# GRU tile: products of the sums first, the candidate's state part in a bank of its own, two banks of sums in the last layer

**Profile.** One profiled execution on the slowest core, in us unless ns is written; L12 is line 12 of the kernel. 1 busy time (PEld: TensorE's weight loads), 2 busy tenths in 40 slices (PEclk: granted clock), 3 DMA queues, 4 the chain that ended last, 5 costly groups with the idle time before them and its releaser, 6 DMA issues.

```text
span 930.0 us, 16580 instructions
## 1 busy us (share of the span) xinstructions
PE 886.0 (95%) x5495; PEld 529.4 (57%) x5495; DVE 444.3 (48%) x1164; ACT 290.0 (31%) x609; POOL 75.5 (8%) x244
## 2 busy tenths in 40 slices
PE   2779999999999999999999999999999999999996
PEld 1348777777777865444444544445464455555553
DVE  7956888888887201021112413336253133334345
ACT  3365566666666311011111202222231111222122
POOL 0210111000000025551000000000000000000000
PEclk9989999999999999999999999999999999999999
DMA  6100000000000410000000101111401000000101
GB/s 191 30 2 2 4 22 17 16 16 22 17 16 16 144 32 3 3 3 1 1 0 24 44 14 39 46 46 51 137 20 31 10 25 24 23 23 23 30 28 31
DMA packets 37009, 28.50 MB, mean 31 GB/s; under 512 B 12870, under 2 KB 35554, under 8 KB 36925
## 3 DMA queue, kind: packets, MB, share of 16 engines
q1 hardware_dynamic: 36252, 26.97, 9.6%
q10 hardware_dynamic: 672, 0.41, 0.2%
HBM read 17.56 MB, written 9.81 MB: 29 GB/s over the span
## 4 chain that ended last, share of the span: by engine, by line
PE 92%; DVE 5%; issue 1%; ACT 1%; SPq 0%; DMA 0%; DVEq 0%
PE ps L1233 42%; PE ps L905 12%; PE ps L807 10%; PE ps L642 9%; PE ps L1244 5%; PE ps L646 5%; PE ps L1263 2%; PE ps L886 2%; DVE node_b L914 1%; PE ps L842 1%; PE ps L854 1%; PE ps L874 1%; PE ps L627 1%; PE ps L818 0%; DMA count<-in_dst 0%
## 5 line engine op out<-in xcount | busy, mean ns | idle before, releaser
L1233 PE MATMUL ps<-count,node_b 128*128 128x512 f16 (+3 forms) x1400 | 270.5, 351 | 0.4 <-DVE node_b L1395 0.3
L807 PE MATMUL ps<-node_b 128*128 128x175 f16 x808 | 192.9, 259 | 13.7 <-issue 7.8
L1233 PEld LDWEIGHTS ps<-count,node_b 128*128 128x128 f16 (+2 forms) x1400 | 121.5, 98 | 142.1 <-issue 7.3
L905 PE MATMUL ps<-node_a,count 128*128 128x256 f16 x1050 | 200.7, 277 | 0.2 <-DVE node_a L1026 0.2
L914 DVE TENSOR_TENSOR node_b<-node_b 128x1024 f16<-128x1024 f16 (+2 forms) x303 | 161.7, 587 | 0.0
L1109 ACT ACTIVATE count<-ps 128x500 f32 x202 | 122.8, 608 | 96.7 <-PE ps L807 94.9
L1233 PE MATMUL ps<-count,node_a 128*128 128x512 f16 (+2 forms) x700 | 134.7, 352 | 0.0
L807 PEld LDWEIGHTS ps<-node_b 128*128 128x128 f16 x808 | 79.8, 99 | 62.7 <-issue 28.4
L905 PEld LDWEIGHTS ps<-node_a,count 128*128 128x128 f16 x1050 | 101.1, 100 | 4.2 <-ACT count L1109 0.4
L1233 PEld LDWEIGHTS ps<-count,node_a 128*128 128x128 f16 (+1 forms) x700 | 60.0, 97 | 73.9 <-issue 7.1
L1325 DVE SCALAR_TENSOR_TENSOR work<-ps,dinv,params 128x256 f32<-128x256 f32 (+1 forms) x25 | 12.0, 480 | 125.0 <-PE ps L1244 125.0
(11 more groups left out here) (210 smaller groups left out, 787.9 us busy)
## 6 DMA issues: line engine op xcount, KB each, us to landing
node_a<-in_x SPq DMA_DIRECT2D x4, 768.0 KB, 8.4
table_scratch<-agg SPq DMA_DIRECT2D x21, 128.0 KB, 1.8
node_b<-table_scratch SPq DMA_DIRECT2D x3, 768.0 KB, 6.6
xt<-x_scratch SPq DMA_DIRECT2D x16, 128.0 KB, 2.1
out<-scaled SPq DMA_DIRECT2D x16, 128.0 KB, 1.7
xt<-in_x SPq DMA_DIRECT2D x12, 128.0 KB, 2.0
params<-in_x SPq DMA_DIRECT2D x12, 128.0 KB, 2.0
x_scratch<-xt SPq DMA_DIRECT2D x12, 128.0 KB, 1.7
```

The source lines that it names most:

```text
L807: return PE.matmul(window(s)[:, :, keys], low, key_hot[k][:, j, :, i].rearrange("p (t w) -> p t w", w=SPAN), start=(s == 0 and j == 0), st ...
L905: last = PE.matmul(out_slot(u)[0:m, :], count[:, t, u * P:u * P + m], node_a[:, t, part, :], start=(t == 0 and part == 0), stop=(t == T - ...
L1233: last = PE.matmul(ps[:, b, 0:cols], nodes[0:k, t, part, f * P:(f + 1) * P], count[0:k, t, c * CHUNK:c * CHUNK + cols], start=(n == 0 and ...
```

**Timings so far.**

| what | value |
|---|---|
| time, median of 3 runs | 934.09 us (934.08 to 934.76) |
| the profiled execution's own time | 933.93 us |
| its span in the profile | 930.0 us |
| TensorE busy | 886.0 us, 95% of the span |
| VectorE busy | 444.3 us, 48% |
| ScalarE busy | 290.0 us, 31% |
| TensorE's share of the chain that ended last | 92% |
| granted clock | 0.99 |
| 850 to 880 us: TensorE busy | 30.00 of 30.00 us |
| 905 to 930 us: TensorE busy | 16.63 of 25.00 us |

**Task.**

```python
def _gru_cell(x, h, w_ih, w_hh, b_ih, b_hh):
    gi = x @ w_ih.T + b_ih
    gh = h @ w_hh.T + b_hh
    i_r, i_z, i_n = jnp.split(gi, 3, axis=-1)
    h_r, h_z, h_n = jnp.split(gh, 3, axis=-1)
    r = jax.nn.sigmoid(i_r + h_r)
    z = jax.nn.sigmoid(i_z + h_z)
    n = jnp.tanh(i_n + r * h_n)
    return (1.0 - z) * n + z * h
...
h = jnp.maximum(_layernorm(x, axis=-1), 0.0)
x = x + gcn(h, edge_index, W1, b1, W2, b2, W3, b3)
h = jnp.maximum(_layernorm(x, axis=-1), 0.0)
msg = h[src] + relvectors[edge_type_16]
red = segment_sum(msg, dst)
x = x + _gru_cell(red, h, w_ih, w_hh, b_ih, b_hh)
```

**Change tried.** In a GRU tile TensorE now does the two products of the sums for r and z first, and waits for the transposed state only ahead of the two that use it. Then comes the state part of the candidate, in bank 2 (one for all tiles, so it waits until VectorE has read the tile before), and then its input part. VectorE adds the bias of the state part as soon as that is there, multiplies by r, adds the input bias, and adds the input part last. Bank 2 is taken from the ring of sums, which has two banks in the last layer.

```diff
@@ -232,7 +232,7 @@
         x1_tile = [xt[0][:, :], xt[1][:, :], piece(flat_a, D, F32)]
         h_tile = [scaled[0][:, :], scaled[1][:, :], piece(flat_a, D, F32)]
         AHEAD = len(x1_tile)
-        H_BANK, RZ_BANK, N_BANK = 3, (4, 5), (6, 7)
+        NH_BANK, H_BANK, RZ_BANK, NI_BANK = 2, 3, (4, 5), (6, 7)
         assert at_piece[0] <= T * 2 * D
 
 
@@ -559,8 +559,8 @@
         x1_in = [sem(f"x1_in{k}") for k in range(AHEAD)]
         out_done = [sem(f"out_done{k}") for k in range(AHEAD)]
         gru_w_in, gru_b_in = sem("gru_w_in"), sem("gru_b_in")
-        h_made, h_turned, h_out, rz_done, n_done, biased, gates, n_sum, n_due, new_n, z_used, result = (sem(n) for n in (
-            "h_made", "h_turned", "h_out", "rz_done", "n_done", "biased", "gates", "n_sum", "n_due", "new_n", "z_used", "result"))
+        h_made, h_turned, h_out, rz_done, nh_done, nh_read, n_done, biased, gates, n_sum, new_n, z_used, result = (sem(n) for n in (
+            "h_made", "h_turned", "h_out", "rz_done", "nh_done", "nh_read", "n_done", "biased", "gates", "n_sum", "new_n", "z_used", "result"))
 
         def gru_load_sp(order, i):
             t = order[i]
@@ -615,7 +615,7 @@
                 gru_turn_act(order, i + 1)
             ACTE.wait_ge(biased, i + 1)
             ACTE.activation(gate_rz[k][0:m, :], gate_rz[k][0:m, :], ACT.Sigmoid).then_inc(gates, 1)
-            ACTE.wait_ge(n_due, i + 1)
+            ACTE.wait_ge(n_sum, i + 1)
             ACTE.activation(work[k][0:m, :], work[k][0:m, :], ACT.Tanh).then_inc(new_n, 1)
 
         def gru_turn_pe(order, i):
@@ -632,25 +632,30 @@
             if i == 0:
                 gru_turn_pe(order, 0)
                 PE.wait_ge(gru_w_in, 32)
-            PE.wait_ge(h_out, i + 1)
             if i >= 2:
                 PE.wait_ge(n_sum, i - 1)
-            rz, nn = RZ_BANK[k], N_BANK[k]
+            rz, ni = RZ_BANK[k], NI_BANK[k]
             hs = [h_t[k][:, f, 0:m] for f in range(HALVES)]
-            for n, (l, w, f) in enumerate([(sums[f], w_ih_sb, f) for f in range(HALVES)] +
-                                          [(hs[f], w_hh_sb, f) for f in range(HALVES)]):
-                done = PE.matmul(ps[0:m, rz, 0:2 * D], l, w[:, f, 0:2 * D], start=(n == 0), stop=(n == 2 * HALVES - 1))
+            for f in range(HALVES):
+                PE.matmul(ps[0:m, rz, 0:2 * D], sums[f], w_ih_sb[:, f, 0:2 * D], start=(f == 0), stop=False)
+            PE.wait_ge(h_out, i + 1)
+            for f in range(HALVES):
+                done = PE.matmul(ps[0:m, rz, 0:2 * D], hs[f], w_hh_sb[:, f, 0:2 * D], start=False, stop=(f == HALVES - 1))
             done.then_inc(rz_done, 1)
-            for col, ls, w in ((0, sums, w_ih_sb), (D, hs, w_hh_sb)):
-                for f in range(HALVES):
-                    done = PE.matmul(ps[0:m, nn, col:col + D], ls[f], w[:, f, 2 * D:G], start=(f == 0), stop=(f == HALVES - 1))
+            if i:
+                PE.wait_ge(nh_read, i)
+            for f in range(HALVES):
+                done = PE.matmul(ps[0:m, NH_BANK, 0:D], hs[f], w_hh_sb[:, f, 2 * D:G], start=(f == 0), stop=(f == HALVES - 1))
+            done.then_inc(nh_done, 1)
+            for f in range(HALVES):
+                done = PE.matmul(ps[0:m, ni, 0:D], sums[f], w_ih_sb[:, f, 2 * D:G], start=(f == 0), stop=(f == HALVES - 1))
             done.then_inc(n_done, 1)
             if i + 1 < T:
                 gru_turn_pe(order, i + 1)
 
         def gru_tile_dve(order, i):
             m, k, slot = rows(order[i]), i % 2, i % AHEAD
-            rz, nn = RZ_BANK[k], N_BANK[k]
+            rz, ni = RZ_BANK[k], NI_BANK[k]
             rz_gate, v, h = gate_rz[k], work[k][0:m, :], h_tile[slot][0:m, :]
             if i == 0:
                 DVE.wait_ge(gru_b_in, 64)
@@ -660,15 +665,16 @@
             if i >= 2:
                 DVE.wait_ge(result, i - 1)
             DVE.tensor_tensor(rz_gate[0:m, :], ps[0:m, rz, :], bias_rz[0:m, :], ALU.add).then_inc(biased, 1)
-            DVE.wait_ge(n_done, i + 1)
-            DVE.tensor_tensor(v, ps[0:m, nn, D:2 * D], bias_hn[0:m, :], ALU.add).then_inc(*dve_seq.up())
-            DVE.wait_ge(*dve_seq.now)
+            DVE.wait_ge(nh_done, i + 1)
+            DVE.tensor_tensor(v, ps[0:m, NH_BANK, 0:D], bias_hn[0:m, :], ALU.add).then_inc(nh_read, 1)
+            DVE.wait_ge(nh_read, i + 1)
             DVE.wait_ge(gates, i + 1)
             DVE.tensor_tensor(v, v, rz_gate[0:m, 0:D], ALU.mult).then_inc(*dve_seq.up())
             DVE.wait_ge(*dve_seq.now)
-            DVE.tensor_tensor(v, ps[0:m, nn, 0:D], v, ALU.add).then_inc(n_sum, 1)
-            DVE.wait_ge(n_sum, i + 1)
-            DVE.tensor_tensor(v, v, bias_in[0:m, :], ALU.add).then_inc(n_due, 1)
+            DVE.tensor_tensor(v, v, bias_in[0:m, :], ALU.add).then_inc(*dve_seq.up())
+            DVE.wait_ge(*dve_seq.now)
+            DVE.wait_ge(n_done, i + 1)
+            DVE.tensor_tensor(v, ps[0:m, ni, 0:D], v, ALU.add).then_inc(n_sum, 1)
             DVE.wait_ge(new_n, i + 1)
             DVE.tensor_tensor(h, h, v, ALU.subtract).then_inc(*dve_seq.up())
             DVE.wait_ge(*dve_seq.now)
@@ -1216,12 +1222,19 @@
 
         H_LAYER = HALVES * NC
 
+        def sums_bank(h):
+
+            ring = AGG_RING if h < 2 * H_LAYER else AGG_RING - 1
+            if h < 2 * H_LAYER + ring and ring < AGG_RING:
+                return h % ring, 2 * H_LAYER
+            return h % ring, max(h - ring + 1, 0)
+
         def sums_pe(h, nodes, c, f, tail_rows, ready_at, between):
 
             cols = min(CHUNK, N - c * CHUNK)
-            b = h % AGG_RING
-            if h >= AGG_RING:
-                PE.wait_ge(sums_out, h - AGG_RING + 1)
+            b, read = sums_bank(h)
+            if read:
+                PE.wait_ge(sums_out, read)
             first = ready_at is not None
             sources = [t for t in order if t != T - 1] if first else range(T - 1)
 
@@ -1401,7 +1414,7 @@
 
         def sums_act(h, to, cols, inverse_scale):
             ACTE.wait_ge(sums_done, h + 1)
-            ACTE.activation(to[:, 0:cols], ps[:, h % AGG_RING, 0:cols], ACT.Copy, scale=inverse_scale).then_inc(sums_out, 1)
+            ACTE.activation(to[:, 0:cols], ps[:, sums_bank(h)[0], 0:cols], ACT.Copy, scale=inverse_scale).then_inc(sums_out, 1)
 
         def layers_act():
             for u in range(EARLY, T):
```

**Outcome.** New time over old: 0.996, so close to no change.

The changed kernel takes 930.82 us (median of 6 runs, 930.24 to 931.46). The kernel before took 934.68 us (934.08 to 935.26, 6 runs) beside it. The ratio is 0.996, with a 95% interval of 0.995 to 0.997: 3.9 us less.

What follows compares the result with a forecast made beforehand. The prediction took TensorE to bound the kernel where the change acts. Four gaps at 0.7 us (2.8) plus 0.5 us at the end made 3.3 us off 934.09, so 930.8 us, range 930.0 to 931.9.

Steps and rivals of the forecast that it cites:

- TensorE bounds this stretch: Last layer: TensorE is busy throughout, idle only before a tile's first product, four times for 0.5 us and once for 0.6.
- a gap costs more than its length: First product of five tiles: closing a gap of 0.52 us is worth up to 0.75 us.
- the 0.7 us that was taken: Gain assumed for each of the four gaps that count, 4 x 0.7 = 2.8 us in all.
- a weight load that would show behind the transposes: Start of a tile: some of this load stays visible, so 0.7 us per gap was taken, not 0.75.
- a slow start of 0.23 us: TensorE's eight passes of a tile: 3.67 us after a gap, 3.44 us without one.
- the last tile's own gap does not add: Last tile: the sigmoid waits for VectorE's bias add, held by the tile before, so four of five gaps count.
- the other 20 tiles gain nothing: Remaining tiles of the last layer: they have no gap, so their gain is nothing.
- the end gains 0.5 us: Behind the last product: state part ready earlier, only the sigmoid holds VectorE's multiply, which can start 0.5 us earlier.
- the third bank of sums is not missed: Passes of sums: a bank has a whole pass to be read in, so losing one costs nothing.
- the way to slower: New waits inside 25 tiles, even when met, cost TensorE 0.23 us each, 5.8 us, giving 936.6 us; slower had chance 0.03.

**Why the prediction was right, and which terms of it were off.**

**The main cause.** TensorE stood still ahead of the first product of five tiles, because that product waited for ScalarE's copy of the transposed state, which it does not read. These were the first tile and the four that run back to back at the end, with no sums between them. The change moves this wait behind two products that read only the sums. In the kernel before with nothing but the wait moved, the time was 930.74 us, against 930.82 for the whole change and 934.26 to 934.68 for the kernel before. From the first tile's transposes to the last operation both took 249.14 us, the kernel before 252.84. With the wait alone put back in the changed kernel the time was 933.85 us, which cannot be told from the kernel before, all five gaps returned, and this stretch took 252.41 us.

**That TensorE bounds this stretch, and the gaps are on the path: right.** With the gaps gone, the waits of 2.1 us (four tiles) and 0.6 us (one) vanish from TensorE's list, and nothing takes their place. The rest of the last layer is unchanged but for the 0.2 us below. The forecast said that TensorE stands still only ahead of a tile's first product; 0.7 us ahead of the first transposes and 0.3 us ahead of the first sums stand in the list too, before and after the change.

**That a gap costs more than its length: right, and slightly more than the 0.7 us that was taken.** The first tile went from 6.21 us to 5.41 (transposes to transposes), the three back-to-back ones that count from 18.41 to 16.14 together, or 6.14 to 5.38 each. That is 0.80 + 2.27 = 3.07 us where 2.8 was forecast. The forecast held back a little for a weight load that would show behind the transposes; none does. In the changed kernel the weights of a tile's first product start to load at 898.45 us, while the transposes of 898.34 us still run, 0.11 us ahead of that product. With the wait ahead they could not: the load began at 899.29, 0.03 us before the product, after 0.73 us without any load. The Trainium skill, "TensorE: Matmul & The Clock Gate", section "Step-by-step: what each phase is for", says that the engine pulls weight loads ahead of running products while the products keep their order. The trace agrees: without the wait the load starts while the transposes run.

**That the rest of a gap's price is a slow start of 0.23 us: wrong in its reading, though the total is right.** The forecast compared pieces of the profile's chain (the work followed back from the last instruction), 3.67 us for the gates' products behind a gap and 3.44 without one. But such a piece ends only where the modelled end of its last product is reached: behind the first back-to-back gap it ended at 902.99, and the next product had started at 902.83. By the starts in the timeline, the first product came 0.90 us behind the start of the transposes instead of 0.22, so 0.68 us late, of which the idle row shows 0.52. The products behind it took 3.51 us instead of 3.44, so only 0.07 us is slowness. Late and slow together are 0.75 us, which is the 0.76 to rounding.

**That the last tile's own gap does not add: right.** The last tile's bias add of the gates starts 4.91 us behind its transposes in the kernel before (921.74 - 916.83) and in the changed one (919.39 - 914.48). VectorE is still in the tile before until then, so an earlier end of the gates' products buys nothing there. What sets that time begins at the last transposes: ScalarE copies the transposed state first and then does the sigmoid of the tile before, and that tile's multiply starts 1.42 us behind the transposes in both kernels (918.25 - 916.83 and 915.90 - 914.48).

**That the other 20 tiles gain nothing: wrong by 0.2 us.** The stretch from the second tile's transposes to those of the first back-to-back tile went from 218.28 us to 218.08. It comes from the three tiles that run behind half a pass of sums over the chunk of only 53 nodes, 24 or 26 products in 0.60 to 0.65 us. These sums leave off 0.82 to 0.87 us behind the start of the transposes, hardly later than the copy, which ends 0.80 us behind it; and the weight load that the wait holds back started at 0.87 to 0.91 us, and without the wait at 0.80 to 0.85. So the first product started 0.95, 0.90 and 0.90 us behind the start of the transposes, and 0.83, 0.87 and 0.83 in the changed kernel. With the wait put back it was 0.95, 0.91 and 0.90 again. No idle row shows this, because the modelled end of the sums (681.13 us) lies behind the start of the product that waited (681.09). The chain hides it in the gates' products, 3.63, 3.54 and 3.59 us there and 3.52 after, but from their own start to the candidate's they took 3.51 or 3.52 us both ways.

**That the end gains 0.5 us: a little too large (0.43 to 0.44 was measured), and too narrow in its reason.** The forecast put this down to the candidate's state part coming first. But with the wait moved alone, and the candidate's products as they were, the multiply by r also starts 6.36 us behind the last transposes instead of 6.80. TensorE is early enough there anyway, as the last tile's gap is gone: the bias add of the state part starts at 5.58 us instead of 6.34, and the sigmoid is what remains; it ends 6.26 us behind the last transposes in the kernel before and in the changed one. With the new order and bank but the wait put back the multiply is at 6.37. Either of the two brings the multiply to the same limit, and together they bring no more. The difference to 0.54 us is the 0.10 us between the sigmoid's end and the multiply, which the forecast had left out. So in this kernel the candidate's new order, its own bank and the smaller ring are worth nothing beside the moved wait.

**That the third bank of sums is not missed: right.** With three banks (the wait moved alone) and with two (the whole change) the stretch takes 249.14 us, and no pass starts with a wait. The Trainium skill, "Perfetto Trace Analysis", section "Matmul Optimizations", advises using all eight PSUM banks for parallelism. Here the last layer uses eight both ways, and which of these two ways they are shared out makes no difference, by the two equal stretches.

**That the way to slower, a cost of the new waits inside each tile, would not come: right.** With the wait between the two products of the sums' part, that part takes 1.72 us, the same as without one, and the time is 930.35 us. The 0.23 us that this way would have charged each tile was, as said above, mostly not slowness at all.

The sum was 4 x 0.7 + 0.5 = 3.3 us; the traces show 3.07 + 0.20 + 0.43 = 3.70, the last of these from the last transposes to the last operation. The medians differ by 3.86 us, or by 3.44 against the 15 later runs of the kernel before (934.26). That 930.82 came out so close to the forecast 930.8 is in part luck: the gain was forecast about 0.4 us too small, and the start, 934.09, was the lowest of the three medians measured for the kernel before. The two misses cancel.

**What to carry to other kernels.**

A wait belongs directly ahead of the first instruction that reads what it guards; products that read something else, put between producer and wait, hide the producer for free. One product was enough here, since it ends 1.08 us behind the start of the transposes and the copy 0.80 us behind it, and the weight load of the next product still fits between. Price a gap from the start of one period to the next, with and without it, and not by the idle time shown: 0.52 us of idle was 0.76 us here. Where two rows touch, compare starts with starts, since the ends of products are modelled. When two edits relieve the same wait, test each alone, since their gains need not add: the moved wait alone gave 0.44 us at the end, the new order with its bank alone 0.43, and both together 0.44.

**What the runs showed of the hardware.**

A wait of TensorE cost more than its idle row tells: the product came 0.68 us late where the row said 0.52, and the gates' products behind it took 0.07 us longer (3.51 us instead of 3.44). A product also came late where no idle row was shown: behind 24 or 26 products of 53 columns it started up to 0.12 us later with the wait ahead of it. A wait that was long met cost nothing that can be seen, even between two products that accumulate into the same bank: behind sums over 512 nodes the pair took 1.72 us with it and without it. A wait met late held the next weight load back by 0.21 us and still cost nothing, as the load ended about 0.03 us before its product was due.
